# Setting up, shifting and ranking in another order and form, in a fused WKV and expert kernel

### What does this kernel compute?

```python
def step(carry, kv_t):
    p, q, o = carry
    kt, vt = kv_t
    no = jnp.maximum(o, u + kt)
    A = jnp.exp(o - no)
    E = jnp.exp(u + kt - no)
    y = (A * p + E * vt) / (A * q + E)
    ...
...
    top_vals, top_idx = jax.lax.top_k(logits, TOP_K)
    top_w = jax.nn.softmax(top_vals, axis=-1)
    expert = top_idx[:, 0]
    weight = top_w[:, 0]
    ...
    act = jax.nn.silu(gate) * up
    out_e = jnp.einsum('eti,ehi->eth', act, down_w)
...
x = x + _wkv(w, u, _layernorm(x), ctx_2048)
x = x + _ffn(_layernorm(x), router_w, gate_w, up_w, down_w)
```

### What was edited?

The shift, minus mean times scale, is made by four one-column instructions in which the scale is a pointer scalar, in place of one instruction over four columns with two tensors. The rows of the first block are loaded as four transfers, each with its own semaphore, and each statistic waits for its own; the waits for the rows of the set of buffers 0 count one transfer less. The weights w and u are loaded ahead of the constants, and the exponentials of the set-up come first on ScalarE. On VectorE the bonus comes ahead of the first statistics, three casts of tables between these and the first shift, and the router set-up (with the diagonal matrices) ahead of the second block's step instead of behind it. The pass that finds the first best expert ran for six blocks within step 9 and for the last two at the end; it now runs for seven blocks behind the last residual and for the last one at the end. The last block's statistics are split: the second half and the aggregates stand behind lo_b.

```diff
@@ -212,6 +212,7 @@
             "setup_v", "exp_wu_ready", "diag_ready", "rwt_tr", "rwt_ready"))
 
         x_in, xt_in, v_in, rows_out = (sems(n, 2) for n in ("x_in", "xt_in", "v_in", "rows_out"))
+        x0_in = sems("x0_in", JT)
         six1_ready, mv1_ready, lnv1_ready, rstd1_ready, nmr1_ready, xn_ready = (sems(n, 2) for n in (
             "six1_ready", "mv1_ready", "lnv1_ready", "rstd1_ready", "nmr1_ready", "xn_ready"))
         kt_ready, ek_ready, eb_ready, ev_ready, sv_ready, sk_ready = (sems(n, 2) for n in (
@@ -314,6 +315,10 @@
 
         @blk.sync
         def _(sp):
+            def load_first_rows():
+                for j in range(JT):
+                    sp.dma_start(xr[0][:, j, :], x_v[:, 0, j]).then_inc(x0_in[j], 16)
+
             def load_rows(t):
                 i, h = t
                 wait(sp, xn_ready[h], 2 * i)
@@ -353,7 +358,7 @@
                 if active(s, LAG):
                     store(back(t, LAG, 2))
 
-            load_rows((0, 0))
+            load_first_rows()
             run_blocks(step, 0, STEPS)
             for k in range(4):
                 wait(sp, put_out[k], 16 * len(range(k, TILES, 4)))
@@ -396,7 +401,7 @@
             def normalise_last(t):
 
                 i, h = t
-                wait(pool, x_in[h], 16 * (i + 1))
+                wait(pool, x_in[h], 16 * (i + h))
                 wait(pool, nmr1_ready[h], i + 1)
                 wait(pool, kt_ready[h], 2 * i)
                 j = JT - 1
@@ -455,9 +460,9 @@
 
         @blk.scalar
         def _(act):
-            act.dma_start(kc[:, :], consts).then_inc(const_in, 16)
             act.dma_start(wu[:, 0, :], w).then_inc(wu_in, 16)
             act.dma_start(wu[:, 1, :], u).then_inc(wu_in, 16)
+            act.dma_start(kc[:, :], consts).then_inc(const_in, 16)
             act.dma_start(rw[:, :], router).then_inc(rw_in, 16)
             nc.scalar.preload_act_table_set("natural_log_exp_and_others")
 
@@ -536,7 +541,7 @@
 
             def normalise(t):
                 i, h = t
-                wait(act, x_in[h], 16 * (i + 1))
+                wait(act, x_in[h], 16 * (i + h))
                 wait(act, nmr1_ready[h], i + 1)
                 wait(act, kt_ready[h], 2 * i)
                 for j in range(JT - 1):
@@ -584,11 +589,11 @@
                     ln2(before4)
                     rstd2(before4)
 
+            exp_wu()
             act.wait_ge(const_in, 16)
             ln1((0, 0))
             get_rstd1((0, 0))
             normalise((0, 0))
-            exp_wu()
             run_blocks(step, 1, STEPS)
             nc.scalar.preload_act_table(ACT.Silu)
 
@@ -827,6 +832,12 @@
                                            exp_w[:, g:g + 1].unsqueeze(2).to_broadcast([P, SEQ, T - 1]))
                 last.then_inc(decay_ready, 1)
 
+            def setup_tables():
+                dve.wait_ge(const_in, 16)
+                vec.tensor_copy(order_b[:, :], kc[:, K_ORDER:K_ORDER + P])
+                vec.tensor_copy(iota_b[:, :], kc[:, K_IOTA:K_IOTA + P])
+                vec.tensor_copy(tile_b[:, :], kc[:, K_TILE:K_TILE + NT])
+
             def setup_router():
 
                 dve.wait_ge(rw_in, 16)
@@ -836,9 +847,6 @@
                 last.then_inc(diag_ready, 1)
                 dve.wait_ge(setup_v, 3)
                 vec.tensor_scalar_mul(rmean[:, :], rsum[:, :], 1.0 / C).then_inc(setup_v, 1)
-                vec.tensor_copy(order_b[:, :], kc[:, K_ORDER:K_ORDER + P])
-                vec.tensor_copy(iota_b[:, :], kc[:, K_IOTA:K_IOTA + P])
-                vec.tensor_copy(tile_b[:, :], kc[:, K_TILE:K_TILE + NT])
                 dve.wait_ge(setup_v, 4)
                 vec.tensor_scalar_sub(rwc[:, :], rw[:, :], rmean[:, 0:1]).then_inc(rwt_tr, 1)
 
@@ -848,9 +856,11 @@
 
             def stats1(t):
                 i, h = t
-                wait(dve, x_in[h], 16 * (i + 1))
+                wait(dve, x_in[h], 16 * (i + h))
                 wait(dve, xn_ready[h], 2 * i)
                 for j in range(JT):
+                    if t == (0, 0):
+                        wait(dve, x0_in[j], 16)
                     last = vec.bn_stats(six1[h][:, j, :], xr[h][:, j, :])
                 last.then_inc(six1_ready[h], 1)
                 wait_apart(dve, six1_ready[h], i + 1)
@@ -862,8 +872,10 @@
 
                 i, h = t
                 wait(dve, rstd1_ready[h], i + 1)
-                vec.scalar_tensor_tensor(out=nmr1[h][:, :], in0=mv1[h][:, :, 0], scalar=-1.0, in1=rstd1[h][:, :],
-                                         op0=ALU.mult, op1=ALU.mult).then_inc(nmr1_ready[h], 1)
+                for j in range(JT):
+                    last = vec.tensor_scalar(nmr1[h][:, j:j + 1], mv1[h][:, j, 0:1], rstd1[h][:, j:j + 1], -1.0,
+                                             ALU.mult, ALU.mult)
+                last.then_inc(nmr1_ready[h], 1)
 
             def scan(t, state, data, ready, done):
 
@@ -904,18 +916,25 @@
                     last = vec.max(row[h][:, j, TOP:TOP + 8], logit_ps[:, j, :])
                 last.then_inc(logit_read[h], 1)
 
-            def stats2(t):
-
-                i, h = t
-                for j in range(JT):
-                    if j % 2 == 0:
-                        wait(dve, rows_read[h], 2 * i + j // 2 + 1)
+            def stats2_half(t, q):
+
+                i, h = t
+                wait(dve, rows_read[h], 2 * i + q + 1)
+                for j in (2 * q, 2 * q + 1):
                     last = vec.bn_stats(six2[h][:, j, :], row[h][:, j, 0:C])
                 last.then_inc(six2_ready[h], 1)
-                wait_apart(dve, six2_ready[h], i + 1)
+
+            def stats2_join(t):
+                i, h = t
+                wait_apart(dve, six2_ready[h], 2 * i + 2)
                 for j in range(JT):
                     last = vec.bn_aggr(row[h][:, j, MEAN:RSTD + 1], six2[h][:, j, :])
                 last.then_inc(mv2_ready[h], 1)
+
+            def stats2(t):
+                stats2_half(t, 0)
+                stats2_half(t, 1)
+                stats2_join(t)
 
             done = [0]
 
@@ -944,10 +963,6 @@
                     stats2(back(t, 4, 2))
                 if active(s, 0):
                     shift1(t)
-                if s == BLOCKS + 1:
-                    for h in range(2):
-                        dve.wait_ge(logit_read[h], BLOCKS // 2 - 1)
-                    first_best(0, NT - 2 * JT)
                 if active(s, 1):
                     scan(back(t, 1, 2), sk, ek, ek_ready, sk_ready)
                 if active(s, 2):
@@ -955,26 +970,28 @@
                 if active(s, 1):
                     scan(back(t, 1, 2), sv, ev, ev_ready, sv_ready)
 
+            setup_bonus()
             stats1((0, 0))
+            setup_tables()
             shift1((0, 0))
-            setup_bonus()
             setup_decay()
+            setup_router()
             dve.wait_ge(decay_ready, 1)
-            run_blocks(step, 1, 2)
-            setup_router()
-            run_blocks(step, 2, 3)
+            run_blocks(step, 1, 3)
             keep_router()
             run_blocks(step, 3, BLOCKS + 2)
             final = ((BLOCKS - 1) // 2, (BLOCKS - 1) % 2)
             late = back(final, 1, 2)
             add_last(final)
             keep_logits(late)
+            dve.wait_ge(logit_read[0], BLOCKS // 2)
+            dve.wait_ge(logit_read[1], BLOCKS // 2 - 1)
+            first_best(0, NT - JT)
             stats2(late)
             keep_logits(final)
-            dve.wait_ge(logit_read[0], BLOCKS // 2)
             dve.wait_ge(logit_read[1], BLOCKS // 2)
-            first_best(NT - 2 * JT, NT)
-            stats2(final)
+            first_best(NT - JT, NT)
+            stats2_half(final, 0)
             dve.wait_ge(rank_ready, 1)
             dve.wait_ge(hot_ready, 2)
 
@@ -995,6 +1012,8 @@
             link(vec.tensor_scalar(hi_b[:, :], part_hi[:, :], ROUNDER, ROUNDER, ALU.add, ALU.subtract))
             vec.scalar_tensor_tensor(out=lo_b[:, :], in0=hi_b[:, :], scalar=-float(P), in1=slot[:, :],
                                      op0=ALU.mult, op1=ALU.add).then_inc(lo_ready, 1)
+            stats2_half(final, 1)
+            stats2_join(final)
             per_tile = [P, NT, TILES]
             vec.tensor_tensor(at_hi[:, :, :], iota_b[:, 0:TILES].unsqueeze(1).to_broadcast(per_tile),
                               hi_b[:, :].unsqueeze(2).to_broadcast(per_tile), ALU.is_equal).then_inc(at_hi_ready, 1)
```

### What does the profiler show before the change?

The page is one execution under the profiler, slowest core; times in us unless marked ns, Lnnn a source line. Parts: engine busy times, 40 slices in busy tenths (PEclk is TensorE's granted clock), DMA queues, the critical chain, the costliest instruction groups (busy, mean ns, idle before and its releaser), DMA issues.

```text
span 234.4 us, 3706 instructions
## 1 busy us (share of the span) xinstructions
PE 176.5 (75%) x824; PEld 124.3 (53%) x825; DVE 171.0 (73%) x511; ACT 104.1 (44%) x271; POOL 146.1 (62%) x144
## 2 busy tenths in 40 slices
PE   0224888697969789840308999999999999999930
PEld 0212346566665565730205777777777776776720
DVE  0589889999999999779943676766677665865630
ACT  2563877958769676233502333333323333232200
POOL 1085397695959695204446377777777777777550
PEclk9999999977967997755555999999999999999985
DMA  6469185776977356214013133333323233333200
GB/s 199 142 235 325 37 299 173 254 230 238 281 250 253 117 183 184 93 44 145 3 36 103 47 97 109 93 100 94 107 91 112 73 114 91 112 79 99 70 11 0
DMA packets 20679, 31.19 MB, mean 133 GB/s; under 512 B 2510, under 2 KB 14294, under 8 KB 20664
## 3 DMA queue, kind: packets, MB, share of 16 engines
q1 hardware_dynamic: 16472, 21.27, 27.3%
q0 software_dynamic: 3744, 9.51, 13.8%
q10 hardware_dynamic: 448, 0.23, 0.5%
HBM read 22.45 MB, written 9.47 MB: 136 GB/s over the span
## 4 chain that ended last, share of the span: by engine, by line
DVE 33%; PE 23%; issue 16%; POOL 12%; DMA 6%; ACT 5%; POOLq 1%; DVEq 1%; ACTq 0%
PE bank L765 11%; POOL shared L436 7%; DVE sv L874 6%; PE bank L785 6%; DVE six L854 5%; DMA shared<-x_rows,get_id 4%; DVE sk L874 4%; POOL out L442 4%; DVE yt L884 3%; DVE six L913 3%; PE bank L741 2%; DMA shared<-x 2%; DVE at_lo L1006 2%; ACT eb L508 2%; DVE nmr L865 2%
## 5 line engine op out<-in xcount | busy, mean ns | idle before, releaser
L765 PE MATMUL bank<-wgu,ngt 128*128 x156 | 54.3, 471 | 0.1
L442 POOL DMA_INDIRECT out<-ob,put_id x39 | 39.7, 1018 | 18.2 <-issue 11.7
L436 POOL DMA_INDIRECT shared<-x_rows,get_id x39 | 38.1, 977 | 17.9 <-issue 9.8
L785 PE MATMUL bank<-wdn,hht 88*128 x156 | 40.1, 380 | 0.0
L613 ACT ACTIVATE ngt<-bank 128x256 f32<-128x256 f32 x39 | 15.0, 384 | 41.5 <-PE bank L741 41.5
L1032 DVE TENSOR_SCALAR ng<-shared 128x256 f32 (+1 forms) x39 | 19.0, 488 | 19.7 <-DMA shared<-x_rows,get_id 19.1
L765 PEld LDWEIGHTS bank<-wgu,ngt 128*128 128x128 f32 x156 | 27.1, 193 | 9.6 <-issue 1.5
L691 PE MATMUL bank<-kc,shared 128*128 128x128 f32 x64 | 13.1, 371 | 22.2 <-ACT shared L543 22.2
L383 POOL TENSOR_TENSOR x2t<-yt,shared 128x512 f32<-128x512 f32 x15 | 18.8, 1272 | 16.0 <-DVE yt L884 16.0
L785 PEld LDWEIGHTS bank<-wdn,hht 88*128 88x128 f32 x156 | 26.5, 190 | 2.4 <-issue 0.2
L620 ACT ACTIVATE sg<-bank 128x176 f32<-128x176 f32 x39 | 12.4, 317 | 34.3 <-PE bank L765 34.3
(11 more groups left out here) (102 smaller groups left out, 298.0 us busy)
## 6 DMA issues: line engine op xcount, KB each, us to landing
x_rows<-row SPq DMA_DIRECT2D x8, 532.0 KB, 3.8
shared<-x SPq DMA_DIRECT2D x8, 512.0 KB, 4.0
shared<-ctx_t SPq DMA_DIRECT2D x8, 512.0 KB, 6.0
shared<-x_t SPq DMA_DIRECT2D x8, 512.0 KB, 4.0
wgu<-gate_up_t SPq DMA_DIRECT2D x8, 352.0 KB, 6.0
wdn<-down_t SPq DMA_DIRECT2D x8, 176.0 KB
shared<-x_rows,get_id POOLq DMA_INDIRECT x39, 2.8
out<-ob,put_id POOLq DMA_INDIRECT x39, 2.5
```

What stands on the lines that cost most here:

```text
L436: pool.indirect_dma_start(out=xg[:, n, :], out_offset=None, in_=scratch, in_offset=bass.IndirectOffsetOnAxis(ap=get_id[:, n:n + 1], axis=0 ...
L442: pool.indirect_dma_start(out=out, out_offset=bass.IndirectOffsetOnAxis(ap=put_id[:, n:n + 1], axis=0), in_=ob[n % 4][:, :], in_offset=Non ...
L765: last = nc.tensor.matmul(gu_ps[k % 2][:, 0:2 * I], ngt[k][:, g, :], wgu_flat[:, g, bass.ds(at, 2 * I)], start=(g == 0), stop=(g == G - 1))
L785: last = nc.tensor.matmul(o_ps[k % 2][:, 0:C], hht[k][:, a, :], wdn_flat[:, a, bass.ds(at, C)], start=(a == 0), stop=(a == 1))
```

### How long did it take before?

| what | value |
|---|---|
| median of 3 runs | 236.34 us (236.08 to 238.09) |
| the profiled execution's own time | 236.46 us |
| its span | 234.4 us |
| busy: PE, DVE, ACT, POOL | 75%, 73%, 44%, 62% |
| mean granted TensorE clock | 0.882 of full speed |
| chain that ended last, by engine | DVE 33%, PE 23%, issue 16%, POOL 12%, DMA 6%, ACT 5% |
| nmr on DVE, line 865, 8 instructions | 164 / 745 / 914 ns (min, median, max) |
| four aggregates of a block on DVE, line 858 | 0.38 us together |

### What did the forecast say?

VectorE was taken to set the pace in the block pipeline. Start 4.0, shift 2.0 and drain 1.5 sum to 7.5 us; 236.3 less 7.5 gives 228.8 us, range 226.0 to 232.0.

### What happened to the run time?

Faster: a run takes 2.7% less time than it did.

The changed kernel takes 229.95 us (median of 4 runs, 229.87 to 231.63) against 236.59 us for the kernel before (4 runs). The ratio is 0.9726, with a 95% interval of 0.9663 to 0.9789: 6.6 us or 2.8% faster. The profiled execution took 229.88 us, with a span of 227.7 us.

What follows compares the result with a forecast made beforehand.

Steps and rivals of the forecast that it cites:

- The start: Before the steady blocks: three savings taken as 4.3 us, less 0.3 for three more row loads, so 4.0 us.
- The wait for the exponentials: Start: VectorE waits 1.73 us for exponentials that ScalarE computes late; moved ahead, that wait goes.
- The two diagonal products: Start: 1.93 us beside a busy GpSimd; placed before its multiplications start, about 0.5 us.
- The quarters: Start: first statistics, 1.42 us behind the whole load, overlap the transfer when done by quarters, about 1.1 us less.
- The shift: Block pipeline: four one-column instructions at about 0.35 us replace one of 0.90 us that waits for GpSimd; 2.0 us saved.
- a little in the others: Shift in blocks other than the four steady ones: a small saving, counted within the 2.0 us.
- The drain: End of the block pipeline: about 1.5 us from the first-best pass and 0.2 from the statistics, perhaps 0.2 given back; 1.5 summed.
- the first-best pass: Drain: without the pass ahead, the first half of the last division and the residual start earlier, about 1.5 us.
- the 0.2 us allowed for that: Drain: the pass now stands before the last logits are kept, which may give back 0.2 us.
- the split of the last statistics: Drain: the last statistics half (0.75 us) and its aggregates only change place, 0.2 us.
- The expert stage: Stage the change was said to leave untouched; no saving counted.

### Why was the prediction right in sum, and where its steps missed?

228.8 us were forecast, in a range of 226.0 to 232.0, and 229.95 us came. The main cause of the gain is the start of the kernel: with the changes of the start alone (rows in quarters, small loads reordered, exponentials, bonus and casts early, router set-up ahead of block 1) the kernel took 232.01 us, a ratio of 0.98, which is 4.7 of the 6.6 us. Within it the early exponentials carry the rest: with them alone put back behind the first normalisation the changed kernel rose from 229.95 to 235.25 us. The other 2 us come from the drain; the new form of the shift brought nothing. That the sum came so near is in part luck: two terms of the forecast, together more than 3 us, brought little or nothing, and one put at 0.2 us brought about 1.5 us, while the start brought 0.7 us more than forecast.

**The start, forecast at 4.0 us: right in kind, 4.7 us in size.** The forecast added three savings. The wait for the exponentials went as said (1.73 us before). The two diagonal products fell from 1.93 to 0.46 us, as said. The quarters brought 0.55 us at the end of the first statistics, not 1.1, because the last quarter was ready only at 5.86 us, while the whole transfer had been ready at 5.43 us; in the five other kernels with quarters it was 0.5 to 1.0 us. Two small things left the path that the forecast had not counted: the bonus, 0.3 us of VectorE behind the first shift, and the three casts, 0.35 us, which now fill its wait for the scale. What the forecast missed is that the terms hang together. The router set-up is cheap only while GpSimd is idle, and only early exponentials let VectorE reach it in time. Put back late, they cost a wait of 1.95 us and, behind it, 1.94 us in which two VectorE instructions collided with GpSimd's first product. With the router set-up alone put back behind block 1's step the kernel lost 2.7 us.

The diagonal products and the subtraction read one tensor from SBUF and write to SBUF, and both stretched when GpSimd multiplied (0.46 to 1.54 us and 0.34 to 1.20 us). The Trainium skill, in "SBUF — State Buffer", section "Who interferes with whom", says that a tensor_scalar can enter a mode that takes the port pair shared with GpSimd, and that then the one which issues second waits until the other has ended. The trace agrees: with the exponentials late the subtraction ran from 13.03 to 14.23 us, just past the end of GpSimd's second product at 14.08 us.

**The shift, forecast at 2.0 us: this step failed; it brought nothing.** The forecast was that four one-column instructions escape the wait for GpSimd's product. The mechanism was right: the old form waited for it, up to 0.91 us, and the new one ran 0.54 us beside it. The size was not. Four one-column instructions were priced at 0.35 us, after four aggregates in 0.38 us; they took 0.54 to 0.58 us. (By the forecast's own figures, 0.90 less 0.35 us, a steady block would gain 0.55 us, where it put 0.45.) A steady block gained 0.37 us, and one of four gained nothing, since VectorE waited 0.47 us of its own there. And in blocks 0, 1 and 2, where GpSimd stood idle at that point and the old form took 0.16 us, the new form cost 0.42 us more each; the forecast had "a little in the others" as a gain. Sum: 0.8 to 1.1 us won, 1.3 us lost. With the old shift put back, the kernel took 230.25 us, a ratio of 0.9731 against 0.9726.

The Trainium skill, in "VectorE: DVE Perf Modes", section "The TRN2 errata — SBUF-src ops pay a fixed extra latency per instruction", says that many small tiles pay the fixed cost once each. Here 0.16 us for four columns in one instruction against 0.58 us in four bears that out.

**The drain, forecast at 1.7 us less 0.2 us: about 2.2 us, by another road.** From block 7's statistics to the second gathered tile the changed kernel takes 50.8 us against 53.0 us. Most of the forecast, 1.5 us, stood on the first-best pass, which was to leave the way of the last division. This step failed too. The division did start earlier, but the pass in its late place holds up the last logits, and the 0.2 us allowed for that was too little. With the pass put back, and counted from block 7's statistics, the division ended 0.7 us later (23.63 against 22.96 us), and the rank scan still started 0.2 us earlier (31.12 against 31.31 us). Two kernels with the old shift that differ in the pass and the split together are 2.7 us apart at the rank scan; less the 1.8 us of the split, told below, this leaves the pass some 0.8 us. How much of the difference between these two readings of the pass is TensorE's clock, which fell to half just ahead of the last division in some kernels and not in others (0.6 to 0.7 us), stays open.

What carries the drain is the split of the last statistics, for which the forecast had 0.2 us as a mere change of place. It left out the wait: the second half waited 0.93 us for its rows, and the rank scan stood behind it. From the first half to the scan it is 2.83 us unsplit, in the kernel before and with the changes of the start alone, and 1.00 us with the split kept and only the pass put back, 1.8 us less. The work inserted behind lo_b, the last short step ahead of the tables of tile numbers, is 1.14 us, but lengthened the way from there to the first id instruction by 0.23 us only (9.12 to 9.35 us). Two halves of one set of tables, at_lo, got out of each other's way: GpSimd took 3.89 us for its two instructions instead of 5.04, VectorE 3.08 us for its three instead of 4.14. So about 1.5 us of the split are left at the tiles. This is read from the traces; the split was not run by itself.

**The expert stage, forecast as untouched.** Its work is; its time is not. From the second gathered tile to the end, eight kernels took 110.3 to 112.1 us. The difference is TensorE's clock: it stood at 1.2 GHz when the tiles arrived and rose to 2.4 GHz between 3.6 and 6.9 us later. Half of that delay taken off, all eight come to 108.5 to 108.7 us. The kernel before (4.1 us) and the changed one (3.6 us) both rose early, so this adds only 0.2 us to the gain; in the kernel with the late exponentials it is 1.7 of 5.4 us.

### What carries over to other kernels?

Place short set-up work of VectorE where GpSimd does not yet run, and look for what lets it get there in time: a wait of 2 us moved two instructions into a collision worth as much again. Splitting an instruction to escape a port pays only where the port is really busy; count the blocks in which it isn't, and price each small instruction at its own fixed cost. When a pass is moved off one wait, find what stands behind it at the new place. Ask of a piece that only changes place which wait it takes along. And compare kernels at the same work in the trace, since a clock that falls or rises elsewhere can hide or double a microsecond.

### What did the runs show of the hardware that had not been expected?

- Four one-column tensor_scalar instructions with pointer scalars take 0.54 to 0.58 us, about 0.14 us from one to the next, whether GpSimd runs or not. One instruction over the same four columns with two SBUF tensors takes 0.16 us beside an idle GpSimd and up to 0.91 us beside a busy one.
- A subtraction over 8 partitions and 256 columns grew from 0.34 to 1.20 us beside GpSimd's product: with only 8 partitions touched, it waited all the same.
- Splitting a transfer of 512 KB in four gave the first half by 3.8 us, but the last quarter at 5.86 us instead of 5.43 us. In five other kernels with the same quarters the statistics ended between 5.88 and 6.31 us, against 6.30 us here, so this moment varies by 0.4 us.
- The moment at which TensorE's clock rises after a quiet stage is not tied to the start of the work: 3.6, 4.0, 4.1, 5.0, 5.9, 6.0, 6.6 and 6.9 us behind the same tile in eight kernels with the same expert stage.
- Inside the block pipeline the clock fell to half at other places in each kernel. Where it fell just ahead of the last division, the changed drain took 31.2 to 31.3 us to the rank scan, elsewhere 30.6 us.
- With the new shift VectorE waited 0.47 us in block 6 between its own statistics and aggregates. What makes it wait there stays open.
